# Self attention's buffers on ground of their own in the arena, its weights loaded earlier, and a new order of the interleaved steps

### What does this kernel compute?

```python
def reference(x, ctx_1024, ...):
    x = _layernorm(x + _L0_attn_ref(x, ...))            # attention over the batches before, at each position, 16 heads of 16
    x = _layernorm(x + _L0_xattn_ref(ctx_1024, x, ...)) # Mamba scan over ctx: 256 channels x 16 states, gated by silu(x)
    x = _layernorm(x + _L0_ffn_ref(x, ...))             # 8 experts of rank 16, the best 2 of each token
    x = _layernorm(x + _L1_attn_ref(x, ...))            # causal self attention with rotary q and k, 16 heads of 16
    x = _layernorm(x + _L1_xattn_ref(x, ctx_1024, ...)) # cross attention to ctx, 16 heads of 128, 8 kv heads
    x = _layernorm(x + _L1_ffn_ref(x, ...))             # 8 experts 256 -> 352 -> 256, capacity 128, and a shared one
    return x

# the scan of the second branch, for each batch
def step(state, xs):
    d_t, B_t, C_t, u_t = xs
    dA = jnp.exp(d_t[..., None] * A)
    state = state * dA + (d_t * u_t)[..., None] * B_t[:, None, :]
    y_t = jnp.einsum('ben,bn->be', state, C_t)
    return (state, y_t)
```

### What was edited?

It has three parts. Attn1's weights, its rotated q and k and its feature forms get space at the start of `arena_one` that nothing before attn1 uses; the rest of attn1's buffers lie over those of attn0's projection (`on_qkv0`) or of ssm_front (`on_ssm`), and the helper buffer `rot_b` lies over `p_qk`. The loads of attn1's weights move from ScalarE's queue at the end of `ssm_front 3` to SyncE's queue, behind the first batch's `load_bc(0)` and ahead of the loads for `fold`; the zeroing of the pads of `qk_rot` moves to the start, and the waits go to the first use of what is still shared. `ORDER` is a new list. Before, 8 steps of `ssm 1` and all of `ssm_front 3` stand ahead of `attn1 0`, and all 23 steps of `ssm 1` and 2 of `moe0 1` ahead of `xattn 0`; after, 3 steps of `ssm 1` and 5 of `ssm_front 3` stand ahead of `attn1 0`, and 11 steps of `ssm 1` and none of `moe0 1` ahead of `xattn 0`. Ahead of `xattn 1` stood 2 steps of `ssm 3` and 8 of `moe0 2`, and now stand 1 and none; both lists have all of `ssm 2` ahead of it. The second half of the lists differs in like ways and is cut here.

```diff
 ORDER = """
-    ssm_front 0 7, attn0 0 2, ssm 0 2, attn0 0 1, ssm 0 2, ssm_front 1 1, ssm 0 1, ssm_front 1 1, ssm 0 1,
-    attn0 0 1, ssm 0 2, attn0 0 2, ssm_front 1 1, ssm 0 2, attn0 0 1, ssm_front 1 2, ssm 0 1, attn0 0 1,
-    attn0 1 1, ssm 0 2, ssm_front 1 1, attn0 1 1, ssm 0 1, attn0 1 2, ssm_front 1 1, ssm_front 2 1,
-    attn0 1 1, ssm 0 1, fold 0 1, ssm 0 1, fold 0 2, ssm 0 3, ssm_front 2 1, attn0 1 1, ssm 0 2, attn0 1 1,
-    ssm_front 2 1, ssm 0 1, ssm_front 2 2, attn0 1 1, attn0 2 1, ssm 0 1, ssm_front 2 1, fold 0 1,
-    attn0 2 1, ssm_front 2 1, fold 0 3, moe0 0 1, fold 0 1, ssm 1 1, moe0 0 1, ssm 1 1, moe0 0 3, ssm 1 1,
-    ssm_front 3 1, moe0 0 1, ssm 1 1, moe0 0 3, attn0 2 1, ssm 1 1, attn0 2 3, ssm_front 3 1, ssm 1 1,
-    attn0 2 1, moe0 0 1, attn0 2 1, ssm_front 3 2, moe0 0 1, ssm_front 3 1, attn0 3 1, ssm 1 1,
-    ssm_front 3 2, attn0 3 1, ssm 1 1, attn0 3 1, attn1 0 1, ssm 1 1, attn1 0 1, ssm 1 1, attn0 3 1,
-    ssm 1 1, attn1 0 5, ssm 1 1, attn1 0 1, ssm 1 1, attn1 0 1, ssm 1 1, attn1 0 2, ssm 1 1, attn1 0 1,
-    attn0 3 1, ssm 1 1, attn0 3 1, attn1 0 1, ssm 1 3, attn0 3 1, attn1 0 1, ssm 1 1, attn1 0 1, ssm 1 1,
-    attn1 0 2, attn0 3 1, attn1 0 1, ssm 1 2, attn1 0 2, moe0 1 2, attn1 0 1, xattn 0 1, moe0 1 2,
-    xattn 0 1, moe0 1 1, xattn 0 3, moe0 1 1, ssm 2 1, xattn 0 2, ssm 2 1, moe0 1 2, xattn 0 1, ssm 2 1,
-    xattn 0 1, moe0 1 2, xattn 0 2, moe0 1 1, ssm 2 1, xattn 0 2, ssm 2 1, attn1 1 1, xattn 0 2, ssm 2 1,
-    attn1 1 1, ssm 2 1, xattn 0 1, attn1 1 1, xattn 0 1, attn1 1 4, xattn 0 1, ssm 2 1, xattn 0 1,
-    attn1 1 1, ssm 2 1, xattn 0 2, ssm 2 1, attn1 1 1, xattn 0 2, ssm 2 1, attn1 1 1, ssm 2 1, xattn 0 1,
-    attn1 1 1, ssm 2 1, xattn 0 1, attn1 1 1, ssm 2 1, xattn 0 1, attn1 1 1, ssm 2 1, xattn 0 1, ssm 2 1,
-    attn1 1 3, xattn 0 1, ssm 2 2, xattn 0 1, attn1 1 1, ssm 2 1, xattn 0 1, ssm 2 1, xattn 0 1, attn1 1 1,
...
+    ssm_front 0 7, ssm_front 1 1, ssm 0 1, attn0 0 1, ssm_front 1 1, ssm 0 1, ssm_front 1 1, attn0 0 1,
+    ssm 0 1, attn0 0 2, ssm 0 1, ssm_front 1 2, attn0 0 2, ssm 0 4, ssm_front 1 1, attn0 0 1,
+    ssm_front 1 1, ssm 0 1, attn0 0 1, ssm_front 2 1, attn0 1 1, ssm 0 5, ssm_front 2 1, ssm 0 1,
+    attn0 1 1, ssm 0 1, attn0 1 1, ssm_front 2 1, fold 0 1, ssm 0 3, attn0 1 1, ssm 0 2, attn0 1 2,
+    ssm 0 1, attn0 1 1, ssm_front 2 1, ssm 0 1, attn0 1 1, fold 0 1, attn0 2 2, ssm_front 2 1, moe0 0 1,
+    attn0 2 1, moe0 0 1, attn0 2 3, moe0 0 3, ssm_front 2 2, attn0 2 1, ssm 1 1, fold 0 1, moe0 0 1,
+    ssm 1 1, ssm_front 3 1, moe0 0 2, ssm_front 3 1, attn0 2 1, attn0 3 1, moe0 0 2, fold 0 1, attn0 3 1,
+    ssm_front 3 2, moe0 0 1, ssm_front 3 1, attn0 3 1, ssm 1 1, attn1 0 1, ssm_front 3 1, attn1 0 3,
+    attn0 3 1, fold 0 1, attn1 0 3, ssm 1 1, attn0 3 1, attn1 0 1, ssm 1 1, attn1 0 1, ssm 1 1, attn1 0 2,
+    ssm 1 1, attn1 0 2, ssm 1 1, attn0 3 2, attn1 0 4, ssm 1 1, attn1 0 1, fold 0 1, attn1 0 1, attn0 3 1,
+    ssm 1 1, attn1 0 1, fold 0 2, attn1 0 1, ssm 1 1, xattn 0 5, ssm 1 1, xattn 0 2, ssm 1 1, xattn 0 2,
+    ssm 1 1, xattn 0 2, ssm 1 1, xattn 0 2, ssm 1 1, xattn 0 2, ssm 1 3, xattn 0 2, ssm 1 1, xattn 0 1,
+    ssm 1 2, xattn 0 1, ssm 1 1, xattn 0 1, moe0 1 1, ssm 2 1, xattn 0 1, ssm 2 1, moe0 1 1, ssm 2 1,
+    xattn 0 2, moe0 1 2, xattn 0 2, moe0 1 2, ssm 2 1, xattn 0 1, moe0 1 2, xattn 0 1, moe0 1 1, ssm 2 1,
+    moe0 1 1, xattn 0 2, moe0 1 1, ssm 2 1, xattn 0 1, attn1 1 1, xattn 0 1, ssm 2 1, attn1 1 1, ssm 2 1,
+    xattn 0 2, ssm 2 1, attn1 1 1, xattn 0 2, attn1 1 1, ssm 2 1, attn1 1 3, ssm 2 1, xattn 0 1, attn1 1 1,
+    ssm 2 1, attn1 1 1, ssm 2 1, attn1 1 2, ssm 2 1, attn1 1 1, ssm 2 1, attn1 1 1, ssm 2 2, attn1 1 1,
+    ssm 2 1, attn1 1 4, ssm 2 2, xattn 0 1, attn1 1 1, ssm 2 1, xattn 0 1, ssm 2 1, attn1 1 1, xattn 0 3,
...
 """
@@ -277,32 +275,39 @@
 
 
         one, one_again = arena("arena_one", 13872)
-        x0_feat = one([KD, T])
-        in_pt = one([DI])
-        x_pt = one([2, 2 * DS + DR])
-        dt_pt = one([DI])[2 * DS:2 * DS + DR, :]
-        w_qkv = one([KD, 3 * D])
-        x_pad = one([2, S + DC - 1])
-        tmp_a = one([2, S])
-        tmp_b = one([2, S])
-        bcd = one([T])[0:2 * DS + DR, :]
-        one_again()
         w_qk1 = one([KD, 2 * D])
         w_v1 = one([KD, D])
         w_o1 = one([KD, D])
         qk_rot = one([2, 4 * D])
-        rot_b = one([2 * D])
         q_feat = one([4, S])
         k_feat = one([4, S])
-
-        p_qk = one([2, 12, P])
-        p_t0 = one([2, 4, S])
-        p_t1 = one([2, 4, P])
-        v_aug = one([2, HEADS, 32])
+        neg_max = one([2, 8])
+        o_den = one([2, HEADS])
+        on_qkv0 = one([4096])
+        on_ssm = one([3158])
+
+        in_qkv0, in_qkv0_again = view_of(on_qkv0, 4096)
+        x0_feat = in_qkv0([KD, T])
+        w_qkv = in_qkv0([KD, 3 * D])
+        in_qkv0_again()
+        p_qk = in_qkv0([2, 12, P])
+        v_aug = in_qkv0([2, HEADS, 32])
+        rot_b = p_qk[:, 0, 0:4, :].rearrange("p a b -> p (a b)")
+
+        in_ssm, in_ssm_again = view_of(on_ssm, 3158)
+        in_pt = in_ssm([DI])
+        x_pt = in_ssm([2, 2 * DS + DR])
+        dt_pt = in_ssm([DI])[2 * DS:2 * DS + DR, :]
+        x_pad = in_ssm([2, S + DC - 1])
+        tmp_a = in_ssm([2, S])
+        tmp_b = in_ssm([2, S])
+        bcd = in_ssm([T])[0:2 * DS + DR, :]
+        in_ssm_again()
+        p_t0 = in_ssm([2, 4, S])
+        p_t1 = in_ssm([2, 4, P])
+
         o_heads = qk_rot[:, 0, :].rearrange("p (b s) -> p b s", b=4)
         o_norm, o_feat = k_feat[:, 0:KD, :], q_feat[:, 0:KD, :]
-        neg_max = one([2, 8])
-        o_den = one([2, HEADS])
         one_again()
         w_1 = one([E, KD, HID])
         w_3 = one([E, KD, HID])
@@ -1074,6 +1079,9 @@
                     cos, nsin, sin = (rope[:, h, i, :].unsqueeze(1).broadcast_to([P, 32, 8]) for i in range(3))
                     if b and not h:
                         v.wait_ge(*psum.full("k1t", b - 1, 1))
+                        v.wait_ge(*psum.full("ptb", b - 1, 3, 1))
+                    if not b and not h:
+                        v.wait_ge(*psum.full("v0", NT - 1))
                     V.tensor_tensor(dst[:, :, :, 0], ps[:, :, :, 0], cos, ALU.mult).then_inc(*sg["dve_step"].inc())
                     V.tensor_tensor(dst[:, :, :, 1], ps[:, :, :, 1], cos, ALU.mult).then_inc(*sg["dve_step"].inc())
                     V.tensor_tensor(tb[:, :, :, 0], ps[:, :, :, 1], nsin, ALU.mult).then_inc(*sg["dve_step"].inc())
@@ -1292,14 +1300,6 @@
                 act.wait_ge(*sg["softplus_w"].nth(b))
                 A(du[:, :, b, :], tmp_a, ACT.Ln).then_inc(*sg["softplus_ln"].inc())
                 yield
-                if b == B - 1:
-
-                    act.wait_ge(*psum.full("v0", NT - 1))
-                    act.wait_ge(*sg["delta_ready"].nth(B - 1))
-                    for i in range(B):
-                        act.wait_ge(*sg[f"bc_stored{i}"].nth(0, 16))
-                    for dst, name in ((w_qk1, "w_qk1"), (w_v1, "w_v1"), (w_o1, "w_o1")):
-                        nc.scalar.dma_start(dst, a[name]).then_inc(*sg["ld_attn1"].inc(16))
                 yield
 
             def attn0(b):
@@ -1387,6 +1387,10 @@
                         c = g - 1
                         if c >= 2:
                             act.wait_ge(*psum.full("ov1", b, c - 2))
+                        if not b and not c:
+                            act.wait_ge(*sg["delta_ready"].nth(B - 1))
+                            for i in range(B):
+                                act.wait_ge(*sg[f"bc_stored{i}"].nth(0, 16))
                         drain(p_t0[:, c % 2, :, 0:P], "pta", b, c)
                     if g < 4:
                         if g >= 2:
@@ -1497,6 +1501,9 @@
             G.memset(half_neg[:, :], -0.5).then_inc(*sg["pool_step"].inc())
             G.memset(small[:, :], 0.0).then_inc(*sg["pads_clear"].inc())
             pool.wait_ge(*last())
+
+            G.memset(qk_rot.rearrange("p h (g z) -> p (h g) z", z=2 * DH)[:, :, DH:], 0.0).then_inc(
+                *sg["pads_zeroed"].inc())
 
             norms = [0]
 
@@ -1577,11 +1584,6 @@
                 if not b:
 
                     pool.wait_ge(*psum.full("v0", NT - 1))
-                    pool.wait_ge(*sg["delta_ready"].nth(B - 1))
-                    for i in range(B):
-                        pool.wait_ge(*sg[f"bc_stored{i}"].nth(0, 16))
-                    G.memset(qk_rot.rearrange("p h (g z) -> p (h g) z", z=2 * DH)[:, :, DH:], 0.0).then_inc(
-                        *sg["pads_zeroed"].inc())
                     G.memset(v_aug[:, :, :, DH:], 0.0).then_inc(*sg["pool_step"].inc())
                     pool.wait_ge(*last())
                     G.memset(v_aug[:, :, :, DH:DH + 1], 1.0).then_inc(*sg["ones_ready"].inc())
@@ -1692,6 +1694,9 @@
                             *seen_rows[k % NBC].inc(16))
 
             load_bc(0)
+            load(w_qk1, a["w_qk1"], "ld_attn1")
+            load(w_v1, a["w_v1"], "ld_attn1")
+            load(w_o1, a["w_o1"], "ld_attn1")
```

(27 more changed lines are left out.)

### What does the profiler show before the change?

How to read it: one execution, slowest core, us unless ns; L and a number is a source line. 1 busy time by engine, 2 the same in 40 slices (tenths; PEclk the granted TensorE clock), 3 DMA queues, 4 the chain that set the end, 5 groups by cost and what they waited for, 6 DMA issues and landing times.

```text
span 688.3 us, 9644 instructions
## 1 busy us (share of the span) xinstructions
PE 583.3 (85%) x3204; PEld 436.5 (63%) x3204; DVE 451.5 (66%) x1241; ACT 424.1 (62%) x1101; POOL 104.4 (15%) x100
## 2 busy tenths in 40 slices
PE   3459992527897999999999999999999999999960
PEld 1225671314565777786687787777787888766960
DVE  2799999999968988977787876443336323454116
ACT  2646674432763979994699995768775878531210
POOL 0000110232230112320122231000002000111015
PEclk9779996657569999999899999999999999999995
DMA  7232582121111212201112100000003700052013
GB/s 253 85 78 74 172 255 62 31 92 37 58 29 40 74 38 59 68 13 30 30 55 55 32 1 1 5 2 1 1 1 109 308 1 1 17 198 77 24 46 115
DMA packets 32369, 45.20 MB, mean 66 GB/s; under 512 B 5528, under 2 KB 27824, under 8 KB 31664
## 3 DMA queue, kind: packets, MB, share of 16 engines
q1 hardware_dynamic: 30688, 40.69, 18.8%
q0 software_dynamic: 768, 2.10, 1.0%
q10 hardware_dynamic: 864, 1.80, 0.8%
HBM read 41.30 MB, written 4.33 MB: 66 GB/s over the span
## 4 chain that ended last, share of the span: by engine, by line
PE 76%; DVE 12%; issue 4%; ACT 3%; DMA 2%; POOL 1%; SPq 0%; ACTq 0%; POOLq 0%; DVEq 0%
PE o_psum L707 8%; PE psum L725 8%; PE psum L716 8%; PE psum L740 8%; PE psum L734 4%; PE psum L587 3%; PE psum L812 3%; PE psum L780 3%; PE psum L461 2%; PE psum L601 2%; PE psum L647 2%; PE psum L583 2%; DVE state L984 2%; PE psum L453 2%; PE psum L497 2%
## 5 line engine op out<-in xcount | busy, mean ns | idle before, releaser
L1253 ACT ACTIVATE arena_two<-psum 128x256 f32<-128x256 f32 (+1 forms) x240 | 102.6, 457 | 61.8 <-PE psum L740 24.2
L984 DVE TENSOR_TENSOR_SCAN state<-decay,drive 128x512 f32<-128x512 f32 x64 | 80.6, 1259 | 1.1 <-ACT decay L1337 1.0
L1559 POOL TENSOR_TENSOR y_sum<-y_sum,state 128x512 f32<-128x512 f32 x42 | 57.8, 1376 | 134.6 <-DVE state L992 134.2
L1143 DVE CUSTOM_DVE_ANT_0 arena_two<-psum,arena_two 128x256 f32<-128x256 f32 x128 | 48.9, 419 | 42.6 <-PE psum L725 42.2
L725 PE MATMUL psum<-ctx_t,arena_two 128*128 128x256 f32 x256 | 68.4, 390 | 3.2 <-ACT arena_two L1253 3.1
L740 PE MATMUL psum<-xx_feat,arena_two 128*128 128x256 f32 x256 | 68.1, 389 | 2.1 <-ACT xx_feat L1253 2.1
L707 PE MATMUL o_psum<-arena_two 128*128 128x256 f32 x256 | 67.3, 385 | 1.2 <-ACT arena_two L1253 1.1
L716 PE MATMUL psum<-arena_two 128*128 128x256 f32 x256 | 66.5, 382 | 0.1
L1337 ACT ACTIVATE decay<-delta,a_neg 128x255 f32<-128x255 f32 x128 | 57.4, 510 | 12.3 <-DVE state L984 12.3
L1451 ACT ACTIVATE arena_two<-arena_two 128x256 f32<-128x256 f32 x128 | 63.7, 504 | 2.1 <-DVE arena_two L1143 2.0
L1253 ACT ACTIVATE arena_one<-psum 128x512 f32<-128x512 f32 (+1 forms) x84 | 43.8, 557 | 31.8 <-PE psum L647 8.1
(11 more groups left out here) (213 smaller groups left out, 1060.5 us busy)
## 6 DMA issues: line engine op xcount, KB each, us to landing
bc_all<-bc_dram SPq DMA_DIRECT2D x128, 128.0 KB, 2.9
arena_one<-in_w SPq DMA_DIRECT2D x2, 2816.0 KB, 16.4
arena_two<-in_w SPq DMA_DIRECT2D x1, 3072.0 KB, 11.9
arena_two<-in_wx_q SPq DMA_DIRECT2D x8, 256.0 KB, 3.6
arena_two<-in_wx_o SPq DMA_DIRECT2D x8, 256.0 KB, 3.9
arena_one<-in_x_t SPq DMA_DIRECT2D x1, 1024.0 KB, 6.1
x_tok<-in_x SPq DMA_DIRECT2D x1, 1024.0 KB, 8.1
delta<-xd_dram SPq DMA_DIRECT2D x1, 1024.0 KB, 5.4
```

Source lines behind the costliest of these rows:

```text
L984: V.tensor_tensor_scan(state[:, k % NSTATE, :, :].rearrange("p e s -> p (e s)"), decay[:, k % NB, :, :].rearrange("p e s -> p (e s)"), dri ...
L1143: V.tensor_tensor_reduce(px[:, j, qt, :], ps[:, qt * S:(qt + 1) * S], mask_add[:, b, :], -XSCALE, 3e38, ALU.add, ALU.min, x_nmax[:, j, qt: ...
L1253: return A(dst, src, ACT.Copy).then_inc(*(signal or sg["act_step"]).inc())
L1559: G.tensor_tensor(y_sum[:, :, :], state[:, (k - 1) % NSTATE, :, :] if i == 4 else y_sum[:, :, :], state[:, k % NSTATE, :, :], ALU.add).the ...
```

### How long did it take before?

| | |
|---|---|
| median of 3 runs | 691.76 us (690.7 to 692.13) |
| the profiled execution | 690.14 us, span 688.3 us |
| busy in the span | PE 583.3, DVE 451.5, ACT 424.1, POOL 104.4 us |
| chain that ended last | PE 76%, DVE 12%, issue 4%, ACT 3%, DMA 2% |
| scan steps on DVE, 64 of each, mean | drive 744 ns (L975), scan 1259 ns (L984), state product 665 ns (L992) |

### What did the forecast say?

DVE was taken to bound the head and PE the rest from 225 us on. A start 15 to 25 us sooner, less a third to a half, plus a microsecond or two of clock, gave 691.8 - 14 = 678 us, range 665 to 690.

### What happened to the run time?

Change in run time: -0.85%.

The changed kernel takes 685.54 us (median of 4 runs, 685.2 to 686.68) against 691.76 us: 6.2 us less, a ratio of 0.9915 with a 95% interval of 0.9887 to 0.9943. The profiled execution took 686.68 us, its span is 684.9 us, 3.4 us less than the span before.

A forecast was written before the change was run, and what follows sets the result against it.

The forecast's parts named there:

- the head would start 15 to 25 us sooner: Head of the kernel, batch 0: self attention 0 and cross attention 0 start 15 to 25 us sooner; the latter started at 215.8.
- the wait of 15.1 us for self attention's weights goes: Before self attention 0: PE's transpose of x3 no longer waits for weights, about 12 us of it after x3 was ready.
- a third to a half is given back: After the head: a third to a half of the 15 to 25 us is lost again, since no work disappears.
- DVE, with the deferred scans, would be what holds PE up: Beside cross attention 0 and before cross attention 1: deferred scan steps keep DVE busy, so PE must wait for it.
- The twelve deferred steps: Twelve steps of batch 1's scan, 32 us of DVE, now run beside cross attention 0.
- a microsecond or two of the clock come back: PE at half clock from 175 to 200 us, after thin stretches: part returns, worth a microsecond or two.
- a slower kernel, at 700 us: Through cross attention 0: DVE's queue stops PE at 24 scan steps, about 1 us each; slower by over 0.2%: chance 0.10.

The follow-up runs named there:

- run 20: Not a run label: the text says the new list has PE run 20 steps of cross attention 0 ahead of x2 of batch 1.

### Why was the prediction right in its direction and wrong in its size?

The forecast was 678 us, a gain of 13.8; measured were 685.5, a gain of 6.2.

**The main cause.** The gain comes from batch 0 reaching PE sooner, and it needs both parts of the change. PE transposes x3 of batch 0, which opens self attention 0, at 134.2 instead of 150.2 us, and x4 of batch 0, which opens cross attention 0, at 194.6 instead of 215.8. With the new arena and the old list the kernel took 695.7 us, with the new list and the old arena 701.6, with both 685.5, against 691.8 before. It stays small because cross attention 1 cannot follow: it opens at 313.0 instead of 320.9 us, so 13.3 of the 21.2 us are lost by then. The new list has PE run 20 steps of cross attention 0 ahead of x2 of batch 1, which opens that batch's first expert stage, so that x2 comes 17.5 us later than before, and after that little cross attention is left for self attention 1. From x4 of batch 0 to x4 of batch 1 PE has 625 matmuls in both kernels; in the changed one it is idle for 7.8 us more (10.3 against 2.4) and busy for 5.6 us more, at a mean granted clock of 0.96 instead of 1.00. In self attention 1, from 270 to 313 us, it is idle for 5.2 us and works 10 us at a granted clock of 0.50, where the kernel before had it full at 1.00.

**That the head would start 15 to 25 us sooner** was right: 16.0 us at self attention 0, 21.2 us at cross attention 0. Part of it was work put off and not time won: PE had done 584 matmuls by then instead of 604.

**That the wait of 15.1 us for self attention's weights goes once they have space of their own** holds only for the whole change. With the arena alone the wait changed its name: the projection waited 11.3 us for ScalarE's copy of the transpose, which stands in ScalarE's list behind an exponential that waits for DVE. A wait read off a trace is no promise of what its removal gives; the list decides what stands next. The Trainium skill's page "Trainium Architecture — The Big Picture", section "What this means for kernel authors", says that the engines are independent processors and that one does not block another unless a semaphore stands between them. The trace agrees: PE's 11.3 us end with ScalarE's copy. What the copy itself waited behind was set by the one list that orders the steps on all engines here.

**That a third to a half is given back** is the term of the sum that was mis-sized. Of 21.2 us, 13.3 were gone at cross attention 1 and 18.1 at cross attention 3, which opens 3.1 us sooner. The last 6.0 us went between x4 of batch 2 and x4 of batch 3, where PE has 19 matmuls more than before, is busy for 3.6 us longer and idle for 2.5 us longer.

**That DVE, with the deferred scans, would be what holds PE up** was the step whose mechanism failed, as far as this list goes. The twelve deferred steps were counted as 32 us of DVE; the trace has 7 scans of batch 1 behind the opening of cross attention 0, with their products 20 us, since the last steps of a batch hold no scan. With the last 6 of batch 1's 16 states cut to 32 columns, x2 of batch 1 came 1.9 us sooner relative to cross attention 0. With batch 2's scan cut to 32 columns on DVE and ScalarE, DVE was busy for 24.9 instead of 37.0 of the 43 us from 270 to 313; from x3 to x4 of batch 1 PE's idle time went from 5.2 to 4.2 us, while 4.6 us went with the half clock, which did not appear. So the scans account for some 3 of the 10.3 us in which PE is idle. Whether their load plays a part in the half clock is open. DVE's high busy share before the change was no sign that it would be the limit after. I argued from the share where I should have asked what PE would have left to do.

**That a microsecond or two of the clock come back** is not what the profile shows. The stretch at half clock in the head moved but stayed (0.57 from 150 to 175 us), and a new one came in self attention 1; PE's busy time for the same 3204 matmuls rose from 583.3 to 592.6 us. Over whole runs the changed kernel's mean clock was high all the same. Runs of the kernel before with a mean granted clock of 0.916 to 0.920 took 689.3 us in the mean (7 runs), those with 0.911 to 0.914 took 691.3 (39 runs); the changed kernel's four runs had 0.918 to 0.921 and a mean of 685.7. So at like mean clock the gain is 3.6 us, about what the two profiled executions show (690.14 and 686.68, at 0.914 and 0.919), and some 2.6 us of the 6.2 may go with the clock. The mean also counts the time in which PE is idle, so this split is rough. Whether the list causes the better clock or these four runs were lucky is open; the changed kernel with one product of batch 2's scan cut short, 9 us less of DVE, took between 684.7 and 691.5 us in ten runs, at 0.906 to 0.923.

**That a slower kernel, at 700 us, would come from DVE stopping PE at each deferred step** did not happen: from x4 of batch 0 to x2 of batch 1, where the deferred scans run, PE is idle for 5.0 us in all, and the longest single wait is 1.4 us.

**What stays open.** Holding back 5 or 8 steps of cross attention 0, to have them beside self attention 1, took 694.9 and 696.6 us, because PE then starved at 235 to 255 us instead and ran at a lower clock. So this way of moving its work does not win back the loss. Opening x2 of batch 1 sooner, with fewer steps of cross attention 0 ahead of it, was not tried, and it is the obvious rival to the new list: the kernel before, which opened x2 4.0 us ahead of cross attention 0, left PE idle for only 2.4 us up to cross attention 1. Which link of the chain from x2 to x4 of batch 1, 83.6 us, is the longest was not isolated either.

### What carries over to other kernels?

When stages are interleaved by one list, starting one batch's long stage sooner gains only what the next batch can follow up; write down for both kernels when each stage opens, and look where the head start shrinks. And compare how many matmuls lie ahead of each opening, as part of a head start can be work put off (20 matmuls here). Before counting a wait as a gain, look at what stands behind it in the lists of the engines that come next, as another wait of nearly the same length may be hidden there (15.1 and 11.3 us here). And test a suspected limit by cutting its work: with DVE's load cut from 37.0 to 24.9 of 43 us PE's waits hardly changed, while PE's lower clock, at a busy share of 100%, was 5.6 us of the 13.4 lost.

### What did the runs show of the hardware?

PE's granted clock fell to 0.50, 1.2 of its 2.4 GHz, while PE was recorded as busy all the time: in the changed kernel it was busy for 4.43 of the 5 us from 270 to 275 at 1.00, for 5.00 of 5 from 275 to 280 at 0.98, and for 5.00 of 5 from 280 to 285 at 0.50. The matmuls from 280 us on were self attention's scores, on 16 rows and 128 or 256 columns, their masks and transposes. In the kernel before, self attention 1 ran from 237 to 321 us between cross attention's matmuls, and the clock from 270 to 313 us was 1.00. The Trainium skill's page "TensorE: Matmul & The Clock Gate", section "The HAM clock gate", says that the array's clock is throttled by default and that activity releases it; the trace agrees in the two levels. What brought this fall about, no run here isolates. With batch 2's scan cut to 32 columns the same stretch had a clock of 1.00, and with one of its products cut to one column 0.66, in one profiled execution each.

The mean granted clock of a span also differs from run to run of one kernel, between 0.898 and 0.920 for the 64 runs of the kernel before that the experiments took, and the time with it: 696.2 us in the mean of 12 runs at 0.903 or less, 689.3 us in the mean of 7 runs at 0.916 or more. That is more than the whole change gained, so a difference of this size has to be looked at beside the clock of each run.
